# Border terms of the logits in two wide products per tile, and the last 28 node steps four iterations later

## The diff under test

Two things. The border term's four products of 129 columns per edge tile become two of 258 columns: a pair of chunks shares one product, in which the rows 3 to 5 of `ends` and `fixes` hold the data of the even chunks (m = 0) and the rows 6 to 8 those of the odd ones (m = 1), so that two loads per tile become four of half the size. And the last stage's 28 node steps go from the iterations 26 to 53 to the iterations 30 to 57, the loop being lengthened from 55 to 57; the last edge tile has its last part in iteration 54 of the stage by the kernel's `B_LAST`.

```diff
-OUT_LAST = NT + B_LAST - 2
+OUT_LAST = NT + B_LAST + 2
 OUT_STEPS_AT = list(range(OUT_LAST + 1 - (DENSE_TILES + 10 - OUT_NODES), OUT_LAST + 1))
...
-        ends = sb("ends", [ROWS, 2, T], BF16)
+        ends = sb("ends", [ROWS, 2, J // 2, P], BF16)
...
+        def pair_part(rows, m):
+
+            return rows.rearrange("r (q m f) -> r q m f", q=J // 2, m=2)[:, :, m]
...
-            for i in range(OUT_FIRST, NT + B_LAST + 1):
+            for i in range(OUT_FIRST, OUT_LAST + 1):
...
-                        sp.dma_start(ends[FIX:2 * FIX, k, :], tail_d[:, t * T:(t + 1) * T].broadcast_to([FIX, T])).then_inc(
-                            fix_in[k], 16)
-                        sp.dma_start(fixes[FIX:2 * FIX, k, :], fix_d[l][:, t * J * (D + 1):(t + 1) * J * (D + 1)]).then_inc(
-                            fix_in[k], 16)
+                        for m in range(2):
+                            sp.dma_start(ends[(m + 1) * FIX:(m + 2) * FIX, k], pair_part(tail_d[:, t * T:(t + 1) * T].broadcast_to(
+                                [FIX, T]), m)).then_inc(fix_in[k], 16)
+                            sp.dma_start(pair_part(fixes[(m + 1) * FIX:(m + 2) * FIX, k], m),
+                                         pair_part(fix_d[l][:, t * J * (D + 1):(t + 1) * J * (D + 1)], m)).then_inc(fix_in[k], 16)
...
-                        pe.wait_ge(fix_in[k], slot_count(in_slot(2, k, l, 32), t, k, 2, 32))
+                        pe.wait_ge(fix_in[k], slot_count(in_slot(2, k, l, 64), t, k, 2, 64))
...
-                        for j in range(J):
-                            nc.tensor.matmul(ps[j // 2][:, j % 2, :], ends[:, k, j * P:(j + 1) * P],
-                                             fixes[:, k, j * (D + 1):(j + 1) * (D + 1)], start=j % 2 == 0, stop=False)
+                        for n in range(2):
+                            nc.tensor.matmul(bank[3 + n][:, 0:2 * (D + 1)], ends[:, k, n, :],
+                                             fixes[:, k, n * 2 * (D + 1):(n + 1) * 2 * (D + 1)], start=True, stop=False)
```

## The computation

```python
m = concatenate([h[src], w]); tmp = relu(m @ W1.T + b1)
h_N = segment_sum(tmp, dst); x = layernorm(x + relu(concatenate([h, h_N]) @ W2.T))

h = x
for l in range(3):                       # edge_index = (src, dst)
    q, k, v, skip = h @ Wq + bq, h @ Wk + bk, h @ Wv + bv, h @ Ws + bs
    logits = sum(q[dst] * k[src], -1) / sqrt(d)
    alpha = softmax of logits over the edges with the same dst
    h = segment_sum(alpha[:, None] * v[src], dst) + skip     # relu between layers
out = layernorm(x + h)
```

## Baseline

| what | value |
|---|---|
| median of 3 runs | 2302.01 us (2300.29 to 2304.13) |
| profiled execution, its time and span | 2307.06 us, 2305.2 us |
| busy share PE, DVE, ACT, POOL | 90%, 88%, 73%, 60% |
| granted TensorE clock, mean | 0.974 |
| scatter `out_rows<-hT` on POOL (L1121) | 196 times, mean 1007 ns |
| scaling of a node tile's rows on ACT (L484) | 4 per tile, mean 483 ns |
| store of a 256 KB tile, issue to landing (`u<-e`) | 3.4 us |

### One profiled run, no edit

The page is one execution under the profiler, slowest core; times in us unless marked ns, Lnnn a source line. Parts: engine busy times, 40 slices in busy tenths (PEclk is TensorE's granted clock), DMA queues, the critical chain, the costliest instruction groups (busy, mean ns, idle before and its releaser), DMA issues. The chain is left out here.

```text
span 2305.2 us, 52402 instructions
## 1 busy us (share of the span) xinstructions
PE 2071.8 (90%) x14246; PEld 1645.6 (71%) x14246; DVE 2027.2 (88%) x9892; ACT 1682.1 (73%) x3960; POOL 1379.5 (60%) x1415
## 2 busy tenths in 40 slices
PE   5899999999999999988988998999998989779993
PEld 4688888887878787766766576666676767677773
DVE  6799998989999999998888698877899988999994
ACT  2688888888788888866656775556766765788885
POOL 3577777740777777266774276771365653177646
PEclk8999999999999999999999999999999998999997
DMA  7787777765666666456987566886555544666542
GB/s 118 137 230 220 208 221 211 225 201 156 179 186 191 183 191 175 122 162 177 254 235 216 160 180 198 242 241 196 157 172 157 167 144 140 154 209 197 181 150 93
DMA packets 563729, 422.72 MB, mean 183 GB/s; under 512 B 82500, under 2 KB 490608, under 8 KB 563439
## 3 DMA queue, kind: packets, MB, share of 16 engines
q1 hardware_dynamic: 519103, 330.32, 49.7%
q0 software_dynamic: 43904, 88.44, 14.7%
q10 hardware_dynamic: 432, 0.60, 0.1%
HBM read 225.97 MB, written 194.74 MB: 183 GB/s over the span
## 5 line engine op out<-in xcount | busy, mean ns | idle before, releaser
L1012 POOL DMA_INDIRECT er<-u,slot_rows x588 | 566.6, 964 | 435.5 <-issue 308.7
L484 ACT ACTIVATE ob<-zb,fbias,ri 128x128 f32<-128x128 f32 x784 | 320.9, 483 | 4.3 <-DVE ri L559 2.9
L1121 POOL DMA_INDIRECT out_rows<-hT,logit_c x196 | 197.3, 1007 | 159.2 <-issue 158.5
L1025 POOL DMA_INDIRECT found_rows<-table_d,chunk_i x196 | 185.2, 945 | 154.0 <-DVE chunk_i L1653 59.0
L1012 POOL DMA_INDIRECT er<-in_x,src_all x196 | 189.1, 965 | 103.5 <-issue 46.2
L764 DVE SCALAR_TENSOR_TENSOR g1T<-bseg,g1T,bank 128x128 f32<-128x128 uint8 x567 | 196.3, 346 | 46.0 <-PE bank L1369 22.1
L578 DVE TENSOR_SCALAR x<-yb,mv,ri 128x128 f32<-128x128 f32 x784 | 236.7, 370 | 0.0
L1012 POOL DMA_INDIRECT er<-in_x,dst_all x196 | 195.1, 995 | 63.6 <-issue 46.1
L450 ACT ACTIVATE xT<-bank 128x512 f32<-128x512 f32 x196 | 116.3, 593 | 152.4 <-PE bank L382 151.3
L398 PEld LDWEIGHTS bank<-ws_s,h2T 128*128 128x128 f32 x1568 | 208.1, 195 | 7.3
L411 PE MATMUL bank<-w2a_s,xT 128*128 128x128 f32 x1568 | 211.2, 279 | 0.3 <-DVE ri L559 0.3
(11 more groups left out here) (252 smaller groups left out, 5593.8 us busy)
## 6 DMA issues: line engine op xcount, KB each, us to landing
xr<-in_x SPq DMA_DIRECT2D x196, 256.0 KB
u<-e SPq DMA_DIRECT2D x196, 256.0 KB, 3.4
out_rows<-ob SPq DMA_DIRECT2D x196, 256.0 KB
hs_d<-er SPq DMA_DIRECT2D x147, 256.0 KB
u<-r SPq DMA_DIRECT2D x98, 256.0 KB
hr<-hs_d SPq DMA_DIRECT2D x98, 256.0 KB
bseg<-seg_d SPq DMA_DIRECT2D x147, 128.0 KB
msg_d<-mrow SPq DMA_DIRECT2D x49, 256.0 KB
```

The costliest lines, as they stand in the source:

```text
L484: op = nc.scalar.activation(ob[:, k, j, :], zb[:, u % 4, j, :], ACT.Identity, scale=ri[:, u % 4, 0, j:j + 1], bias=fbias[:, u % 4, j:j + 1])
L1012: gp.indirect_dma_start(er[:, t % 4, j, 0:D], None, rows, bass.IndirectOffsetOnAxis(ids[:, t * J + j:t * J + j + 1], 0)).then_inc(done[t % ...
L1025: gp.indirect_dma_start(found_rows[:, k, j, :], None, table_d, bass.IndirectOffsetOnAxis(chunk_i[:, PAIR * r + j:PAIR * r + j + 1], 0)).th ...
L1121: gp.indirect_dma_start(out, bass.IndirectOffsetOnAxis(scat_all[:, t * J + j:t * J + j + 1], 0), hT[:, t * T + j * P:t * T + (j + 1) * P], ...
```

## Timing with the edit

The edit hardly moved the run time (-0.33%).

The changed kernel takes 2294.72 us (median of 20 runs, 2289.35 to 2301.18) against 2302.32 us before: ratio 0.9967, 95% interval 0.9957 to 0.9977, or 7.6 us less (5.3 to 9.9). The execution profiled after the change took 2291.65 us, so this pair of traces differs by 15.4 us, more than the medians do.

What follows compares the result with a forecast made beforehand. VectorE was taken to bound the last stage and GpSimd's scatter queue its end; 7 to 8 us from the move plus at most 3 us, partly hidden, from border products gave 2295 us, range 2287 to 2303.

Steps and rivals of the forecast that it cites:

- the move of the last stage's 28 node steps: End of the last stage: node steps in the final edge iterations start the last scatter near 2284, 7 to 8 us earlier.
- The queue at the end: Last stage: GpSimd scatters back to back, 5.17 us a tile; node steps there slow edge tiles and remove the two-tile queue.
- The last node store as the new limit: Last tile: its scatter waits for the last node tile's store, about 11 us after the sum, so starts near 2284.
- the last node sum itself: Last stage, VectorE: taken at 2263.49 before, the sum falls in the last edge result's iteration, near 2273, after the move.
- the other side: Last four node steps become latency chains of some 5 us each, final store near 2295, time 2307 us; slower 0.10.
- The border products: Each edge tile on TensorE: merging four products into two saves 0 to 0.02 us for each of 147 tiles, at most 3.
- partly hidden, as forecast: Edge tiles: the border products' saving, at most 3 us, was taken to lie partly hidden by VectorE.

## Looking back

### Why the time came out as forecast, by another sum

The total was forecast at 2295 us and is 2294.72. That it fits so closely is luck: the sum behind it put 7 to 8 us on the move of the last stage's 28 node steps by four iterations and at most 3 us on the border products, and two errors cancel. Both parts work, but they share the gain more evenly: the wide products alone made the kernel 4.1 us faster (ratio 0.9982, 0.9969 to 0.9996), the move alone 6.0 us (0.9974, 0.9962 to 0.9986), both 7.6 us (0.9967, 0.9957 to 0.9977). The main cause of the shorter time is thus both together: the move freed the end of GpSimd's queue of scatters, and the new border products spare TensorE 0.06 us per tile in the attention layers, of which a part reaches the end. By the timed runs the move gives more, but the intervals overlap.

**The queue at the end: right.** The step was that GpSimd's scatters ran back to back at the end because the last iterations, nearly free of node work, delivered edge tiles faster than 5.17 us each; with node steps there the queue would go. It did: before, GpSimd scattered 24 times with no pause above 0.41 us ahead of the last tile's four, after the change it has pauses of 1.33, 0.67 and 0.55 us before three of the last five tiles and a wait of 3.08 us before the last, and with the move alone 1.34, 0.67, 0.56 and 2.82.

**The last node store as the new limit: right in kind, its time a mis-sized term.** The step was that the last tile's scatter would then wait for the last node tile's store. It waits 3.08 us for it in the trace after the change, 2.82 us with the move alone, and not at all without the move. From the last node sum to that scatter it took 10.4 us (2266.09 to 2276.48), as estimated (11). What was too early is the last node sum itself (VectorE's addition that the last node tile's statistics start from): taken from the first skip addition of the last stage, it came at 288.4 us, where the forecast had 281.7 (2273 less 1991.3), and before the change 272.2. Of these 6.7 us, 4.5 are waits of VectorE before the last three node sums (1.77, 0.94 and 1.80 us), where the last three had 0.56 before the change; two of them the trace ends with the node chain's own product on TensorE. The third is 0.85 us longer than with the move alone (0.95), as the product that it follows took 1.92 us at a granted clock of 0.50 after the change and 1.24 with the move alone, where the clock fell 0.7 us into it. The forecast had kept latency of this chain for the other side only, and it took a part of the gain; the rest of the 6.7 us is not broken down. In the traces the stretch from the first skip addition to the last scatter shrank by 3.7 us on the mean (305.6 to 301.9), the timed runs give 6.0 with an interval from 3.2; the forecast's 7 to 8 lie at its upper end. A move by two iterations has no wait for the store but keeps part of the queue (303.0 us) and takes a time not told apart from the move by four (ratio 0.9970 against 0.9967): each of the two limits replaces the other.

**The border products: the step that failed.** The forecast took 0 to 0.02 us per tile for their merging, because the same columns are streamed and the next product starts 0.24 us after the first border product. The start of the next product is the wrong mark. Before, the first pass of the full-precision logit product starts 0.06 us after the last narrow product, but its second pass only 0.16 us later (1776.89 to 1777.05); after the change the passes follow at 0.11 us at once. The mark that counts is the first load of full-precision weights (first two rows below): from it to the second pass it is 0.22 us in both kernels (1776.83 to 1777.05, 1772.77 to 1772.99), twice the 0.11 us from one such load's start to the next. From the first border product to that load it is 0.18 us before and 0.11 after. So of four narrow products three cost 0.06 us each and the last, too short to cover the load, lies under it; of two wide ones only the first costs its 0.11 us, and the second lasts as long as the load. From the first border product to the second pass that is 0.402 us before and 0.340 after (medians of 147 tiles), 0.062 us a tile, 9 us of TensorE in all, three times the forecast's bound. What of it reaches the end is less sure: the 4.1 us of the wide products alone have an interval from 0.9, which still holds the forecast's 3.

The Trainium skill, on the page "TensorE: Matmul & The Clock Gate", section "LDWEIGHTS (loading the stationary operand)", puts a load at the number of columns divided by 1.2 in ns, which makes 107 ns for 128 columns, an estimate. The full-precision loads here agree with it, seven of them in the last row below spanning 0.86 us, or 0.11 us apart with the last one's 0.19. The bf16 loads of the narrow products, 128 columns too, do not: four such products, each with a load of its own, start 0.06 us apart.

The weight loads of the logit product, before, after, and after from the second on:

```profile
1776.83 0.97 PEld L1353 LDWEIGHTS bank<-a_s,hT 128*128 128x128 f32 x8
```

```profile
1772.77 0.97 PEld L1358 LDWEIGHTS bank<-a_s,hT 128*128 128x128 f32 x8
```

```profile
1772.88 0.86 PEld L1358 LDWEIGHTS bank<-a_s,hT 128*128 128x128 f32 x7
```

**How much of TensorE's time counts: partly hidden, as forecast, but not shown to be hidden by VectorE.** Two more narrow products per tile, 17 us of TensorE, cost 6.2 us (3.2 to 9.0). Leaving all border products out, some 43 us by an estimate from start times, brought 6.0 (2.8 to 9.2). So about a third of added time reaches the end, and of spared time only the first few us. The forecast named VectorE as what hides it. In the last attention layer VectorE has 267 us of work in a window of 291 to 296, and TensorE less (265.6 before, 258.4 after, 256.3 without border products); but the windows stay well above 267, and in the first layer VectorE has 213 us in a window of 247.5 where TensorE has 226. The granted clock is a rival that no run parts from this: over all timed runs it averaged 0.977 before and 0.972 without border products.

**What stays open.** The traces give 7.9 us to the products and 3.7 to the move, the timed runs 4.1 and 6.0; the sums, 11.6 and 10.1, are both above the 7.6 measured together, the second within the intervals. The executions that were profiled differ in the granted clock more than their kernels do: 0.975 on the mean of the three with four narrow products and 0.980 of the three with wide ones, where all timed runs of the same kernels average 0.977 and 0.978. So a part of the trace's 7.9 is likely the choice of executions; how much, no run shows. The new layout with four narrow products was 3.0 us faster (0.9987, 0.9977 to 0.9997) without a shorter stretch of layers in its trace (957.1 against 956.7 us); the timed runs alone do not part the width from the layout, only TensorE's own rows do, and why the layout was faster is not known.

### What to carry to other kernels

Measure what a group of small products costs up to the second product behind it, not the first: a short product ahead of slow weight loads moves its cost into its successor. Before shortening an engine's work, read the busy time of the next engine in the same window: it bounds the gain, though the gain can stop far above it, as it did here. When filler work is moved to fill an idle end, the stores that the last output waits for move with it; the end is then the later of two chains, and both have to be added up with their waits.

### What the runs showed of the hardware

The granted clock, a mean over stretches at 2.4 and at 1.2 GHz, did not simply follow the work: in the last layer it was 0.97 with the wide border products and 0.94 with none at all, though TensorE had the least to do there, and the window was 3.5 us longer (294.30 against 290.80). That a kernel with fewer products had the longer window was not expected. The lower clock is not one execution's chance: over the timed runs it averaged 0.972 without border products (12 runs, 0.965 to 0.979), 0.977 before (22 runs beside them, 0.971 to 0.981) and 0.980 after the change (20 runs, 0.974 to 0.984). How much of the longer window it made, no run shows.

At the end of the last stage TensorE has little work left, and there the clock falls to its lower level: in the trace after the change at 2263.20 us, after some 2 us without a product, and the next product of eight passes took 1.92 us instead of 1.05.
